# Cross-attention in a six-layer decoder kernel: two sequences moved to channels together, and the third head's scores issued after the sums over keys

## The chip, the core and the metric

The kernel runs on one core of one Trainium2 chip. The metric is the device time of one execution in microseconds (us); lower is better. The engines of the core are TensorE (PE, matrix products; PEld is its weight load), VectorE (DVE), ScalarE (ACT), GpSimd (POOL) and SyncE (SP, which issues transfers). Each engine works through its own instructions in program order and waits for the others at semaphores.

## The reference, cut to what matters

Two decoder blocks follow each other on `x` of shape (32, 64, 256), each of an attention, a cross-attention and a feed-forward layer, with a residual and a normalisation over the last axis after each. The change touches the cross-attention of the first block alone:

```python
# x1 = x, x2 = ctx: (32, 64, 256) = (B, C, L); H = 8 heads of D_HEAD = 8 channels
x1t, x2t = swapaxes(x1, 1, 2), swapaxes(x2, 1, 2)
proj = lambda x, W, b: (einsum('blc,dc->bld', x, W) + b).reshape(B, -1, H, D_HEAD).transpose(0, 2, 1, 3)
q, k, v = proj(x1t, Wq, bq), proj(x2t, Wk, bk), proj(x2t, Wv, bv)
scores = einsum('bhqd,bhkd->bhqk', q, k) / sqrt(8)
out = einsum('bhqk,bhkd->bhqd', softmax(scores, axis=-1), v)
out = swapaxes(out.transpose(0, 2, 1, 3).reshape(B, L, C), 1, 2)
x = layernorm(x + out)
```

So each of the 32 sequences has 256 positions, 64 channels and 8 heads of 8 channels, and all 256 x 256 scores of a head are needed.

## The kernel before

**Tiles and units.** The activations stay on the core in `X`, 16 tiles of 128 rows and 256 columns. A tile holds two sequences (`par` 0 and 1) with their 64 channels on 64 partitions each. The work is cut into 64 units: one sequence of one tile and one half of its heads (`half` 0 or 1, four heads). The four heads of a unit lie in four strips of 32 partitions. Two tiles make a turn of 8 units (`TURN_UNITS`); the first and the last turn are written out, and six turns between them run in a loop on every engine.

**The slot.** All engines are written in slots, one for each unit number `u` (`j` is its place in the turn), and in slot `u` they work on units of different age, so that four stages overlap:

- TensorE, in this order (function `slot`): transposed scores `scores_t` of heads 2 and 3 of unit u-2, mixed with the scores of heads 0 and 1 of unit u (`scores`, L582); the projection to queries and keys of unit u+2 (`project`, L661); the row maxima of unit u-1 spread over the queries (`max_rows`, L605); the scores of head 2 of unit u; the sums over keys of unit u-2 (`sum_keys`, L618), then `scores_t` of heads 0 and 1 of unit u-1 (L594) around the scores of head 3; every fourth slot the projection to values (`project_v`, L670); and last `to_channels` of unit u-2 (L632), which moves the unit's sums and denominators from head strips to the 64 channels of its sequence, into one half of the rows of `outp`.
- VectorE: `split_max` of unit u-1 (L823 and L824, which write the maxima as two bf16 parts into `maxw`), the maxima of heads 0 and 1 of unit u (`max_heads`, L813, 128x512 from PSUM), a quarter of a tile's reciprocals (L843), the addition of the maxima to the queries of unit u-1 (`add_max_rows`, L830, into `qm`), the maxima of heads 2 and 3, and in some slots work per tile: normalising by the denominators (L848), residual (L853), statistics (L80 to L94), applying them (L108), keeping the values (L836).
- ScalarE: the exponentials of heads 2 and 3 of unit u-2 (`exp_head`, L722), bias and bf16 part of the projection of unit u+2 (`biased` L700, `high_parts` L707), the copy of unit u-2's sums out of PSUM (`keep_sums`, L714, into `os_`), the exponentials of heads 0 and 1 of unit u-1; once a tile a copy of `outp` (`keep_output`, L729).
- GpSimd: two passes over the projection of unit u+2 (`stack`, L779 and L786), which make the operand `qks` of the scores.

**Two banks each.** The scores of a head go to one of two PSUM banks `sp_`, the transposed ones to one of two banks `tp`. So `scores(2)` waits until VectorE has read head 0's, `scores(3)` until it has read head 1's, `scores(0)` and `scores(1)` until the maxima of heads 2 and 3 of the unit before are done, and `scores_t(3)` until the exponential of head 1 is.

**Order of units.** Units count through the halves of one sequence first and then the other: `par, half = j // 2 % 2, j % 2`. `to_channels` runs in each slot with two matmuls (`k` = 0 for the sums, 1 for the denominators; each shows as two records in the trace, since its operands are f32), and a tile's four units accumulate into `outp`: the halves add up on the same 64 rows.

Of the kernel before, what the change touches and what calls it, by code (L numbers as in the profile page):

```python
# [28 lines left out]
P = 128  # L29
NB, S, D = 32, 64, 256  # L30
# [89 lines left out]
def wait_past(eng, sem, value):  # L120

    if not isinstance(value, int) or value > 0:
        eng.wait_ge(sem, value)
# [357 lines left out]
TURN_UNITS = 8  # L481
# [16 lines left out]
def cross_attention(nc, shared, X, aps, cross, ffn):  # L498
# [9 lines left out]
    with ctx:  # L508
        sb = lambda n, s, d=f32: ctx.enter_context(nc.sbuf_tensor(n, s, d))
# [3 lines left out]
        w_qk, w_v, bias_qk, lo_rows, bias_v, gather = cross.dst  # L513
# [9 lines left out]
        maxw = sb("b_maxw", [P, 2, QT, P], bf16)  # L523
        vs = sb("b_vs", [P, 2, QT, 2 * CH, STRIP])
        pt = sb("b_pt", [P, 2, HALF, QT, D])
        os_ = sb("b_os", [P, 2, D])
        oc = sb("b_oc", [P, 2, 2, D])
        rden = sb("b_rden", [P, D])
        onorm = sb("b_onorm", [P, D])
# [4 lines left out]
        projp, mp, pvp, outp = (pb("b_" + n) for n in ("projp", "mp", "pvp", "outp"))  # L534
# [8 lines left out]
        t_full, exped, pv_full, os_ready = (sem("b_" + n) for n in ("t_full", "exped", "pv_full", "os_ready"))  # L543
        lo_ready = sem("b_lo_ready")
        gathered, out_read, normed = sem("b_gathered"), sem("b_out_read"), sem("b_normed")
# [18 lines left out]
        @block.tensor  # L564
        def _(pe):
            def slot(i, j, first=False, drain=False, more=True):


                u = i * TURN_UNITS + j
                old1, old2 = not (first and j < 1), not (first and j < 2)  # L570
                if drain and j == 1:
                    old1 = False

                def scores(n):

                    if drain:
                        return
                    pe.wait_ge(stacked, u + 1)
                    wait_past(pe, maxed, u * HALF + (n - 1))
                    r = strip(n)  # L580
                    for qt in range(QT):
                        ins = nc.tensor.matmul(sp_[n % 2][:, qt * D:(qt + 1) * D], qks[r, j % 4, 0, qt * P:(qt + 1) * P],  # L582
                                               qks[r, j % 4, 1, :], start=True, stop=True)
                    ins.then_inc(s_full, 1)

                def scores_t(hh, ago):

                    if not (old1 if ago == 1 else old2):
                        return
                    pe.wait_ge(qm_ready, u - ago + 1)  # L590
                    wait_past(pe, exped, (u - ago) * HALF + (hh - 1))
                    r = strip(hh)
                    for kt in range(QT):
                        ins = nc.tensor.matmul(tp[hh % 2][:, kt * D:(kt + 1) * D], qks[r, (j - ago) % 4, 1, kt * P:(kt + 1) * P],  # L594
                                               qm[r, (j - ago) % 2, :], start=True, stop=True)
                    ins.then_inc(t_full, 1)

                def max_rows():

                    if not old1:  # L600
                        return
                    pe.wait_ge(maxw_ready, u)
                    wait_past(pe, v_kept, i * 2 + (j + 3) // 4)
                    for qt in range(QT):
                        ins = nc.tensor.matmul(mp[:, qt * P:(qt + 1) * P], maxw[:, (j - 1) % 2, qt, :],  # L605
                                               shared["identb"][:, :], start=True, stop=True)
                    ins.then_inc(m_full, 1)

                def sum_keys():

                    if not old2:
                        return
                    pe.wait_ge(exped, (u - 1) * HALF)
                    wait_past(pe, os_ready, u - 2)
                    par, half = (j - 2) // 2 % 2, (j - 2) % 2
                    for kt in range(QT):
                        for hh in range(HALF):
                            ins = nc.tensor.matmul(pvp[STRIP * hh:STRIP * (hh + 1), 0:D],  # L618
                                                   vs[:, (j - 2) // 4 % 2, kt, par * CH + half * HALF + hh, :],
                                                   pt[:, j % 2, hh, kt, :], start=(kt == 0), stop=(kt == QT - 1))  # L620
                    ins.then_inc(pv_full, 1)

                def to_channels():

                    if not old2:
                        return
                    pe.wait_ge(os_ready, u - 1)
                    par, half = (j - 2) // 2 % 2, (j - 2) % 2
                    if (j - 2) % 4 == 0:
                        wait_past(pe, out_read, i * 2 + (j - 2) // 4)  # L630
                    for k in range(2):
                        ins = nc.tensor.matmul(outp[S * par:S * (par + 1), k * D:(k + 1) * D], gather[:, half, k, :],  # L632
                                               os_[:, j % 2, :], start=(half == 0 and k == 0), stop=(half == 1 and k == 1))
                    ins.then_inc(gathered, 1)

                scores_t(2, 2)
                scores(0)
                scores_t(3, 2)
                scores(1)
                if not drain and more:  # L640
                    project(i, j + 2)
                max_rows()
                scores(2)
                sum_keys()
                scores_t(0, 1)
                scores(3)
                scores_t(1, 1)
                if not drain and j % 4 == 0:
                    project_v(i, j)
                to_channels()  # L650

            def project(i, j):

                u = i * TURN_UNITS + j
                par, half = j // 2 % 2, j % 2
                if j % 4 == 0:
                    pe.wait_ge(xs_ready, i * 2 + (j // 4 + 1))
                    pe.wait_ge(c_ld[j // 4 % 2], 16 * (i + (j // 8 + 1)))
                wait_past(pe, xf_ready, u)
                for k, src in enumerate((xs, cs)):  # L660
                    ins = nc.tensor.matmul(projp[:, k * D:(k + 1) * D], w_qk[:, par, k, half, :], src[:, j // 4 % 2, :],  # L661
                                           start=True, stop=True)
                ins.then_inc(proj_full, 1)

            def project_v(i, j):

                u = i * TURN_UNITS + j
                wait_past(pe, qm_ready, u)
                for lt in range(QT):
                    ins = nc.tensor.matmul(mp[:, D + lt * P:D + (lt + 1) * P], cs[:, j // 4 % 2, lt * P:(lt + 1) * P],  # L670
                                           w_v[:, :], start=True, stop=True)
                ins.then_inc(v_full, 1)

            cross.wait(pe)
            pe.wait_ge(consts, 3)
            project(0, 0)
            project(0, 1)
            for j in range(TURN_UNITS):
                slot(0, j, first=True)
            with pe.Fori(1, TURNS - 1) as i:  # L680
                for j in range(TURN_UNITS):
                    slot(i, j)
            for j in range(TURN_UNITS):
                slot(TURNS - 1, j, more=(j < TURN_UNITS - 2))
            slot(TURNS, 0, drain=True)
            slot(TURNS, 1, drain=True)

        @block.scalar
        def _(act):
# [4 lines left out]
            def biased(i, j):  # L694

                u = i * TURN_UNITS + j
                act.wait_ge(proj_full, u + 1)
                wait_past(act, stacked, u - 1)
                for k in range(2):
                    ins = nc.scalar.activation(xf[:, j % 2, k, :], projp[:, k * D:(k + 1) * D], ACT.Identity,  # L700
                                               bias=bias_qk[:, k, j % 2:j % 2 + 1], scale=1.0)
                ins.then_inc(xf_ready, 1)

            def high_parts(i, j):
# [5 lines left out]
            def keep_sums(i, j):  # L710
                u = i * TURN_UNITS + j
                act.wait_ge(pv_full, u + 1)
                wait_past(act, gathered, u - 1)
                nc.scalar.copy(os_[:, j % 2, :], pvp[:, 0:D]).then_inc(os_ready, 1)  # L714

            def exp_head(i, j, hh):

# [6 lines left out]

            def keep_output(t, par):

                act.wait_ge(gathered, 4 * (t + 1))
                wait_past(act, normed, t - 1)
                nc.scalar.copy(oc[:, par, :, :].rearrange("p k n -> p (k n)"), outp[:, :]).then_inc(out_read, 1)  # L729

# [16 lines left out]
            for j in range(2):  # L747
                biased(0, j)
                high_parts(0, j)
# [1266 lines left out]
```

## Time and profile before

| | |
|---|---|
| median of three runs | 1457.15 us (1454.36 to 1459.58) |
| profiled execution, its own time | 1462.68 us |
| its span in the trace | 1460.9 us |
| TensorE busy | 1126.8 us (77%) |
| VectorE busy | 969.8 us (66%) |
| ScalarE busy | 620.0 us (42%) |
| GpSimd busy | 600.6 us (41%) |

The profile is that of one execution; the span runs from the first to the last instruction of the program. Busy times are those of the whole span, over layers with different limits, so a single stage has to be cut out before its bound can be read. The cross-attention that the change touches runs from about 393 to 727 us. An idle time in the rows is that of the engine just before an instruction, and the name behind it is what ended it.

### The profile page before, as it was taken

The numbers are of one execution on the slowest core, as the hardware profiler recorded it, in microseconds if no ns is written. First come the engines' busy times: TensorE is split into PE (matmuls) and PEld (weight loads), VectorE is DVE, ScalarE is ACT, GpSimd is POOL, SyncE is SP. The second block draws the span as 40 slices with busy tenths as digits, with TensorE's granted clock in tenths as the row PEclk, the third lists the DMA queues.
The fourth block names the chain that finished last, engine by engine and source line by source line (L and its number), as shares of the span: only waits on it lengthen the run. The fifth ranks groups of instructions, "written<-read, shape, count | busy, mean of one in ns | idle before, by whom it ended". The sixth has DMA issues, their size and how long they took to land. (4 is left out here: it accounts for less than half of the span.)

```text
span 1460.9 us, 21533 instructions
## 1 busy us (share of the span) xinstructions
PE 1126.8 (77%) x6675; PEld 648.2 (44%) x6690; DVE 969.8 (66%) x1870; ACT 620.0 (42%) x1262; POOL 600.6 (41%) x551
## 2 busy tenths in 40 slices
PE   6999999999699999999736767478998211129995
PEld 2463654636444545444325555335555100015553
DVE  3426354363379999999768888568898588881223
ACT  3425334253278888887515556423434211101110
POOL 2314223142345544554137777434453355551000
PEclk9999999999789999999859999889999555559998
DMA  7000000000200000000030000000000000000001
GB/s 307 2 0 0 0 0 0 0 0 0 100 9 9 7 7 7 4 7 5 1 122 1 0 0 1 1 0 2 0 0 1 19 17 9 12 1 0 0 1 58
DMA packets 9742, 25.96 MB, mean 18 GB/s; under 512 B 1760, under 2 KB 4448, under 8 KB 8800
## 3 DMA queue, kind: packets, MB, share of 16 engines
q1 hardware_dynamic: 9120, 21.97, 4.1%
q10 hardware_dynamic: 576, 3.41, 0.6%
q8 instruction: 24, 0.39, 0.1%
q14 instruction: 22, 0.18, 0.0%
HBM read 23.28 MB, written 2.10 MB: 17 GB/s over the span
## 5 line engine op out<-in xcount | busy, mean ns | idle before, releaser
L813 DVE TENSOR_REDUCE b_nmax<-b_sp 128x2 f32<-128x512 f32 x256 | 169.0, 683 | 29.0 <-PE b_sp L582 28.1
L722 ACT ACTIVATE b_pt<-b_tp 128x512 f32<-128x512 f32 x256 | 139.1, 596 | 33.0 <-PE b_tp L594 32.6
L434 DVE TENSOR_TENSOR a_t<-a_proj,a_cosT 128x512 f32<-128x512 f32 x80 | 55.1, 689 | 114.6 <-ACT a_rot L370 114.3
L277 PE MATMUL a_proj<-a_xT,a_wq 128*128 x256 | 118.9, 602 | 0.0
L319 PE MATMUL a_accp<-a_wo,a_og 128*128 128x256 f32 x512 | 118.2, 384 | 0.0
L779 POOL TENSOR_TENSOR b_lo_part<-b_hi,b_xlo_rows 128x512 f32<-128x512 bf16 x64 | 67.2, 1050 | 109.0 <-ACT b_hi L707 109.0
L410 POOL TENSOR_TENSOR a_qr<-a_t 128x512 f32<-128x512 f32 x64 | 81.1, 1267 | 61.9 <-DVE a_t L435 61.9
L319 PEld LDWEIGHTS a_accp<-a_wo,a_og 128*128 128x128 f32 x512 | 95.3, 190 | 23.6 <-issue 12.0
L1625 PE MATMUL e_tp<-ident,e_xs 128*128 128x128 f32 x32 | 8.9, 433 | 109.4 <-POOL e_xs L1674 109.4
L582 PE MATMUL b_sp<-b_qks 32*128 32x256 bf16 x512 | 85.3, 279 | 8.6 <-DVE b_nmax L813 7.4
L786 POOL TENSOR_TENSOR b_qks<-b_lo_part,b_xf 128x512 bf16<-128x512 f32 x64 | 82.1, 1282 | 13.3 <-POOL b_lo_part L779 10.5
L369 ACT COPY a_rot<-a_proj 64x512 f32<-64x512 f32 x80 | 46.6, 582 | 83.7 <-PE a_proj L277 81.5
L383 ACT COPY a_og<-a_op 128x256 f32<-128x256 f32 x128 | 38.4, 387 | 96.8 <-PE a_op L309 96.7
L1158 POOL TENSOR_TENSOR c_h<-c_h 128x512 f32<-128x512 f32 x48 | 62.6, 1305 | 35.9 <-DVE c_h L1238 32.6
L1912 DVE SCALAR_TENSOR_TENSOR f_h<-f_up,f_zsc_in,f_ag 128x512 f32<-128x512 f32 (+1 forms) x24 | 17.8, 748 | 86.5 <-PE f_up L1808 83.9
L435 DVE TENSOR_TENSOR a_t<-a_rot,a_sinT 128x512 f32<-128x512 f32 x80 | 73.6, 920 | 0.0
L632 PE MATMUL b_outp<-b_os,b_xgather 128*64 128x256 f32 x256 | 71.7, 404 | 2.5 <-ACT b_os L714 2.1
L618 PE MATMUL b_pvp<-b_pt,b_vs 128*32 128x256 f32 x1024 | 71.9, 400 | 1.8 <-ACT b_pt L722 1.8
L277 PEld LDWEIGHTS a_proj<-a_xT,a_wq 128*128 128x128 f32 x256 | 46.7, 190 | 59.0 <-issue 57.4
L594 PE MATMUL b_tp<-b_qm,b_qks 32*128 32x256 bf16 x512 | 63.2, 276 | 0.8 <-ACT b_pt L722 0.7
L410 POOL TENSOR_TENSOR a_kr<-a_t 128x512 f32<-128x512 f32 x16 | 20.3, 1268 | 104.4 <-PE a_scp L297 57.9
L1159 POOL TENSOR_TENSOR c_h<-c_h 128x512 f32<-128x512 f32 x48 | 61.7, 1285 | 0.0
(249 smaller groups left out, 2610.2 us busy)
## 6 DMA issues: line engine op xcount, KB each, us to landing
a_wq<-in_wqT SPq DMA_DIRECT2D x4, 512.0 KB, 8.8
a_wo<-in_woT SPq DMA_DIRECT2D x1, 2048.0 KB, 13.9
X<-in_x SPq DMA_DIRECT2D x1, 2048.0 KB, 21.9
b_cs<-in_ctx SPq DMA_DIRECT2D x16, 128.0 KB, 2.1
e_v<-in_ctxT SPq DMA_DIRECT2D x8, 256.0 KB, 2.9
out<-X SPq DMA_DIRECT2D x1, 2048.0 KB, 7.0
a_xT<-in_xT SPq DMA_DIRECT2D x1, 1536.0 KB, 17.7
f_zq_in<-in_zq_in SPq DMA_DIRECT2D x1, 1408.0 KB, 7.1
```

The lines of the kernel that those rows point to most:

```text
L277: ins = nc.tensor.matmul(ps[:, :], w[:, kt, e0:e0 + DH], xT[:, kt, ds(i * ST_TOK, ST_TOK)], start=(kt == 0), stop=(kt == KT - 1))
L319: ins = nc.tensor.matmul(accp[t // 2][:, (t % 2) * D:(t % 2 + 1) * D], og[:, g % 2, hh, t * P:(t + 1) * P], wo[:, g * GROUP + hh, :], star ...
L410: nc.gpsimd.tensor_tensor(dst, t1[:, m % 2, :], t2[:, m % 2, :], ALU.add).then_inc(rope_done, 1)
L435: nc.vector.tensor_tensor(t2[:, m % 2, :], rot[:, m % 2, :], sinT[:, :], ALU.mult).then_inc(t_ready, 1)
L582: ins = nc.tensor.matmul(sp_[n % 2][:, qt * D:(qt + 1) * D], qks[r, j % 4, 0, qt * P:(qt + 1) * P], qks[r, j % 4, 1, :], start=True, stop= ...
L594: ins = nc.tensor.matmul(tp[hh % 2][:, kt * D:(kt + 1) * D], qks[r, (j - ago) % 4, 1, kt * P:(kt + 1) * P], qm[r, (j - ago) % 2, :], start ...
L618: ins = nc.tensor.matmul(pvp[STRIP * hh:STRIP * (hh + 1), 0:D], vs[:, (j - 2) // 4 % 2, kt, par * CH + half * HALF + hh, :], pt[:, j % 2, ...
L632: ins = nc.tensor.matmul(outp[S * par:S * (par + 1), k * D:(k + 1) * D], gather[:, half, k, :], os_[:, j % 2, :], start=(half == 0 and k = ...
L722: nc.scalar.activation(pt[:, j % 2, hh, :, :].rearrange("p k n -> p (k n)"), tp[hh % 2][:, :], ACT.Exp, scale=float(DC) ** -0.5).then_inc( ...
L779: nc.gpsimd.tensor_tensor(lo_part[:, j % 2, :, :], hi[:, j % 2, :, :], lo_rows[:, :].rearrange("p (k a) -> p k a", a=1).broadcast_to([P, 2 ...
L786: nc.gpsimd.tensor_tensor(qks[:, j % 4, :, :], lo_part[:, j % 2, :, :], xf[:, j % 2, :, :], ALU.add)\
L813: nc.vector.tensor_reduce(nmax[:, j % 2, n, :], sp_[n % 2][:, :].rearrange("p (q n) -> p q n", q=QT), AX.X, ALU.max, negate=True).then_inc ...
```

## The change

Units are ordered so that both sequences of a tile go through one half of the heads before either goes on to the other: `half` and `par` change places. `to_channels` then runs in every second slot only, for two units at once, with four matmuls: for each `k` one into the rows of sequence 0 and one into those of sequence 1. The buffer of sums `os_` has four places instead of two, and the counts that `keep_sums`, `to_channels` and `keep_output` wait for are those of pairs. The bias column follows the new order. Apart from that, `scores(2)` moves in TensorE's order from before `sum_keys` to behind it.

```diff
-        os_ = sb("b_os", [P, 2, D])
+        os_ = sb("b_os", [P, 4, D])
...
-                    par, half = (j - 2) // 2 % 2, (j - 2) % 2
+                    half, par = (j - 2) // 2 % 2, (j - 2) % 2
                     for kt in range(QT):
...
                 def to_channels():
 
-                    if not old2:
+                    if not old2 or j % 2 == 0:
                         return
                     pe.wait_ge(os_ready, u - 1)
-                    par, half = (j - 2) // 2 % 2, (j - 2) % 2
-                    if (j - 2) % 4 == 0:
-                        wait_past(pe, out_read, i * 2 + (j - 2) // 4)
+                    half = (j - 2) // 2 % 2
+                    if half == 0:
+                        wait_past(pe, out_read, i * 2 + (j - 3) // 4)
                     for k in range(2):
-                        ins = nc.tensor.matmul(outp[S * par:S * (par + 1), k * D:(k + 1) * D], gather[:, half, k, :],
-                                               os_[:, j % 2, :], start=(half == 0 and k == 0), stop=(half == 1 and k == 1))
+                        for par in range(2):
+                            ins = nc.tensor.matmul(outp[S * par:S * (par + 1), k * D:(k + 1) * D], gather[:, half, k, :],
+                                                   os_[:, (j - 3 + par) % 4, :], start=(half == 0 and k == 0), stop=(half == 1 and k == 1))
                     ins.then_inc(gathered, 1)
...
                 max_rows()
+                sum_keys()
                 scores(2)
-                sum_keys()
                 scores_t(0, 1)
                 scores(3)
                 scores_t(1, 1)
...
-                par, half = j // 2 % 2, j % 2
+                half, par = j // 2 % 2, j % 2
...
-                                               bias=bias_qk[:, k, j % 2:j % 2 + 1], scale=1.0)
+                                               bias=bias_qk[:, k, j // 2 % 2:j // 2 % 2 + 1], scale=1.0)
...
-                wait_past(act, gathered, u - 1)
-                nc.scalar.copy(os_[:, j % 2, :], pvp[:, 0:D]).then_inc(os_ready, 1)
+                wait_past(act, gathered, i * (TURN_UNITS // 2) + (j // 2 - 1))
+                nc.scalar.copy(os_[:, j % 4, :], pvp[:, 0:D]).then_inc(os_ready, 1)
...
-                act.wait_ge(gathered, 4 * (t + 1))
+                act.wait_ge(gathered, 2 * (t + 1))
```

## Rows read from the trace of the kernel before

**Rows 1.** The page, part 1: busy us, share of span, instructions by engine.

```profile
PE 1126.8 (77%) x6675; PEld 648.2 (44%) x6690; DVE 969.8 (66%) x1870; ACT 620.0 (42%) x1262; POOL 600.6 (41%) x551
```

**Rows 2.** Stretch: us, busy PE, PEld, DVE, ACT, POOL (instructions), TensorE's clock, DMA.

```profile
514.54:554.03 39.49, 37.77 (x346) 19.78 (x344) 37.55 (x79) 32.03 (x66) 20.50 (x20) 1.00 0.02 7
```

**Rows 3.** Waits, 478 to 646 us: waiter, releaser, us in total, times, longest.

```profile
DVE b_nmax L813 <- PE b_sp L582: 5.0, 13, 0.4
...
DVE b_vs L836 <- PE b_mp L670: 0.8, 5, 0.2
```

**Rows 4.** Groups by line, 478 to 646 us: busy us, mean ns, idle before.

```profile
L618 PE MATMUL b_pvp<-b_pt,b_vs 128*32 128x256 f32 x548 | 36.8, 385 | 0.0
L632 PE MATMUL b_outp<-b_os,b_xgather 128*64 128x256 f32 x136 | 36.6, 392 | 1.0 <-ACT b_os L714 0.8
...
L824 DVE TENSOR_TENSOR b_maxw<-b_nmax,b_maxw 128x8 bf16<-128x8 f32 x34 | 18.3, 538 | 1.2
...
L823 DVE CAST b_maxw<-b_nmax 128x8 bf16<-128x8 f32 x34 | 15.5, 457 | 0.4
```

**Rows 5.** Timeline of VectorE: start us, duration us, line, operation, tiles, count.

```profile
529.17 1.15 DVE L823 CAST b_maxw<-b_nmax 128x8 bf16<-128x8 f32 x1
530.36 0.20 DVE L824 TENSOR_TENSOR b_maxw<-b_nmax,b_maxw 128x8 bf16<-128x8 f32 x1
...
532.40 1.34 DVE L813 TENSOR_REDUCE b_nmax<-b_sp 128x2 f32<-128x512 f32 x2
533.78 0.18 DVE L823 CAST b_maxw<-b_nmax 128x8 bf16<-128x8 f32 x1
534.00 0.19 DVE L824 TENSOR_TENSOR b_maxw<-b_nmax,b_maxw 128x8 bf16<-128x8 f32 x1
```

**Rows 6.** Timeline of GpSimd, in the same slots.

```profile
529.01 1.27 POOL L786 TENSOR_TENSOR b_qks<-b_lo_part,b_xf 128x512 bf16<-128x512 f32 x1 [0.25 <-POOL b_lo_part L779]
...
534.04 1.27 POOL L786 TENSOR_TENSOR b_qks<-b_lo_part,b_xf 128x512 bf16<-128x512 f32 x1 [0.25 <-POOL b_lo_part L779]
```

**Rows 7.** Timeline of TensorE, from one projection over the next to the third.

```profile
524.99 0.70 PE L661 MATMUL b_projp<-b_xs,b_xw_qk 128*128 128x256 f32 x2
...
530.02 0.70 PE L661 MATMUL b_projp<-b_xs,b_xw_qk 128*128 128x256 f32 x2
...
530.99 0.28 PE L605 MATMUL b_mp<-identb,b_maxw 128*128 128x128 bf16 x2
531.21 0.39 PE L582 MATMUL b_sp<-b_qks 32*128 32x256 bf16 x2
531.52 1.07 PE L618 MATMUL b_pvp<-b_pt,b_vs 128*32 128x256 f32 x16
532.54 0.28 PE L594 MATMUL b_tp<-b_qm,b_qks 32*128 32x256 bf16 x1
...
533.09 1.08 PE L632 MATMUL b_outp<-b_os,b_xgather 128*64 128x256 f32 x4
...
534.62 0.70 PE L661 MATMUL b_projp<-b_xs,b_xw_qk 128*128 128x256 f32 x2
```

**Rows 8.** Timeline of ScalarE, in the slot that begins at 530.02.

```profile
531.19 0.84 ACT L700 ACTIVATE b_xf<-b_projp,b_xbias_qk 128x256 f32<-128x256 f32 x2 [0.19 <-PE b_projp L661]
...
532.66 0.37 ACT L714 COPY b_os<-b_pvp 128x256 f32<-128x256 f32 x1
532.97 1.09 ACT L722 ACTIVATE b_pt<-b_tp 128x512 f32<-128x512 f32 x2
```

**Rows 9.** Stretches of the last turn; columns as in rows 2.

```profile
682.30:686.10 3.80, 2.57 (x18) 1.22 (x16) 3.77 (x8) 3.14 (x7) 1.14 (x2) 1.00 0.00 0
686.10:689.50 3.40, 3.40 (x26) 1.25 (x25) 2.32 (x6) 1.17 (x3) 2.23 (x2) 0.50 0.03 7
```

**Rows 10.** Timeline of TensorE in the last turn: two projections.

```profile
683.29 0.70 PE L661 MATMUL b_projp<-b_xs,b_xw_qk 128*128 128x256 f32 x2
...
690.40 0.70 PE L661 MATMUL b_projp<-b_xs,b_xw_qk 128*128 128x256 f32 x2
```

## The prediction, made before the changed kernel ran

> **What bounds the kernel now.** I read the page's busy shares first [rows 1]: TensorE is busy 77% of the span, but that is an average over six layers, and the change touches one of them, cross-attention. So I cut that stage out of the trace. It is a loop of turns of eight slots, and one turn, 514.54 to 554.03 us, lasts 39.49 us [rows 2]: TensorE is busy for 37.77 of it, VectorE for 37.55, ScalarE for 32.03, at full clock. Two engines at 95% cannot be told apart by shares, so next comes the table of waits over 168 us, four and a quarter turns [rows 3]: VectorE waits for TensorE's scores 5.0 us and for its V projection 0.8 us, 5.8/4.25 = 1.36 us a turn. The rest of its 1.94 idle us a turn are gaps of some 0.04 us between dependent instructions of its own. So VectorE is the bound, and 1.36 us a turn is what a faster TensorE can give back to it.
>
> VectorE's time is not all work. The groups by line [rows 4] give two tiny instructions, L823 and L824 (128x8), a mean of 457 and 538 ns; the timeline shows them at 0.18 and 0.19 us where nothing is in the way [rows 5]. The surplus, 0.62 us a unit or 5.0 us a turn, is a stall behind GpSimd: L823 starts at 529.17 and ends at 530.32, 0.04 us after GpSimd's L786 (529.01 + 1.27 = 530.28) [rows 5, 6]. VectorE's own work is then 37.55 - 5.0 = 32.6 us a turn.
>
> A third pace is a chain through ScalarE. In the slot that begins with the projection at 530.02 [rows 7], ScalarE adds the biases at +1.17, copies the sums at +2.64, starts the exponentials of heads 0 and 1 at +2.95 and ends them at +4.04 [rows 8]; the next projection starts at 534.62, 0.56 us behind them, since scores_t(3), scores(1) and the projection stand in that order in TensorE's queue. That slot is 4.60 us long. TensorE's own sequence, which ends with to_channels from 533.09 to 534.17, is as long, by chance. The slot before it, 524.99 to 530.02, took 5.03 us [rows 7]: there a VectorE stall and TensorE's sequence add up.
>
> **The change, part by part.** *to_channels in pairs.* Before, 4 matmul records a slot take 1.08 us (533.09 to 534.17) [rows 7]. After, 8 records stand in every second slot, with the two sequences in separate column halves. The nearest row is L618: 16 records of 385 ns mean, in four column strips, take 1.02 us (531.52 to 532.54) [rows 4, 7], so four run side by side. By that row the pair costs 1.08 us; one after the other it would cost 1.08 + 4 x 0.23 = 2.00 us (0.23 is one L632 record at its pace, a third of 1.08 - 0.39 [rows 4, 7]). I take 1.08. TensorE sheds 1.08 us in each of 32 slots, 35 us in all. As a saving of time it counts only where TensorE is last. In the slot at 530.02 it is not: exponentials (534.06) and to_channels (534.17) end together, and without the latter the former still hold the next projection. I bound that slot's gain at 0 to 1.08 us and take 0.
>
> The Trainium skill, "TensorEngine Tiling (Array Packing)", section Performance Considerations, says that tiling speeds up TensorE but not the evacuation of PSUM. By TensorE's sum the change would give 35 us; by that rule alone nothing.
>
> *Third head's scores behind the sums.* scores(2) moves from before sum_keys to behind it. It then runs together with heads 0, 3 and 1 in four row strips, and the 0.31 us that it takes alone (531.21 to 531.52) [rows 7] leave TensorE's path. The sums come that much earlier, and a late first maximum no longer holds them up. The price: VectorE's third maximum gets its input only behind the projection (0.97), the maxima of rows (0.22), the sums (1.02) and its own scores (0.39), at projection + 2.6, and the fourth, one maximum of 0.6 later, starts at +3.2 at the earliest. By its own pace VectorE reaches the fourth 2.49 us after the end of L824 (530.56 to 533.05, the second of the pair at 532.40) [rows 5]. L824 ends 0.54 us into the slot shown, +3.03, so there the move would cost 0.17 us; in a slot that L786 has held up, L824 ends about 1 us in (next part), +3.5, and the move costs 0. I take 0; the far bound is 0.17 in each of eight slots, 1.4 a turn.
>
> *Order of units, bias column, counts, four buffers for the sums.* The number of projections, biases and copies is the same, the columns are as wide, and no transfer is moved. The copy of the sums now waits for a pair that left a slot or more earlier, so nothing queues behind it on ScalarE; the copy of the output waits for the end of to_channels in the same slot as before. Cost 0; the bound above is one 0.37 us copy a slot (532.66) [rows 8].
>
> *The stall behind GpSimd.* This cost the change moves without touching its lines. L786 starts 4.02 us behind its slot's projection and ends at +5.29 (534.04, 535.31) [rows 6]. The slot at 530.02 escaped it: L823 at 533.78 and L824 at 534.00 were just ahead of 534.04 [rows 5, 6]. With the fourth maximum at +3.2 or later and L823 0.73 behind it, L823 comes at +3.9 or later and L824 0.22 after that can't pass any more. A caught L823 lets L824 end at projection + 5.29 + 0.04 + 0.23 = +5.56; the fourth maximum follows by 2.49, and the next projection by about 1.1 (the maximum's 0.69, a handshake of 0.06, the scores' 0.3). That is a loop over two slots, 9.15 us: 4.57 a slot, of which 3.63 are VectorE's bare work (2.49 + 0.73 + 0.41) and 0.94 stall. Eight bare slots would stall 7.5 us. But a turn also holds 32.6 - 8 x 3.63 = 3.6 us of work per tile (residual, statistics, normalising, V), which makes L823 arrive later and takes the place of stall: if all of it does, 3.9 us of stall remain, if none, 7.5. Most of that work lies in the slot of the statistics, which can take the place of one stall only; so I take a value between, 5.1, as good as unchanged.
>
> **The sum.** Own work 32.6 + stall 5.1 + gaps of its own 0.5 (1.94 - 1.36 = 0.58 now) = 38.2, rounded, against 39.49; put as a difference, the 1.36 us of waits go and the stall stays. ScalarE's floor, 8 x 4.60 = 36.8, lies below. Six turns in the loop and the first give 7 x 1.36 = 9.5 us; the last turn has other work on VectorE between its maxima, and I give it nothing. The profiled execution took 1462.68 us (span 1460.9) and would take 1453.2; it lies 5.5 us above the median of the three runs, 1457.15, from which the same sum gives 1447.6.
>
> **Rivals.** 0.3%, about what a measurement of this kernel can tell from no change, is 4.4 us.
>
> *TensorE's clock falls (the other side).* In a slot without to_channels TensorE is idle from about +2.65, the end of its scores, until the exponential of head 0 has ended at +3.55. In the last turn of before it was busy only 2.57 of 3.80 us (682.3 to 686.1) at 2.4 GHz, and in the stretch behind that the granted clock was 0.50, 1.2 GHz [rows 9]. That slot, 683.29 to 690.40, took 7.11 us, 2.1 more than the stalled slot of 5.03 [rows 7, 10]. Slots 2 and 6 of each turn (0 and 4 have the V projection there) are at risk, 14 in seven turns. The gain is gone with the fifth fall (9.5/2.1 = 4.5); all fourteen give 1447.6 + 29 = 1477, half of them 1462. Against it: the loop's clock is 1.00 now [rows 2], and the work in a turn stays. Chance 0.13.
>
> *The other engines take it all.* If the stall grows from 5.0 to 6.4 us a turn, the time stays at 1457, within 4.4; ScalarE's evacuation, which paces the slot of 4.60 already, may hold some stalled slots too. For it: the one slot that escaped L786 is now caught. Chance 0.22. At the bound of 7.5 us the turn is 40.6, 1.1 longer, and the time 1465; chance 0.05.
>
> *The column halves don't run together.* to_channels would end at +3.07 + 2.00 = +5.1 and every odd slot last about 5.5, 0.8 longer than in the forecast: 4 x 0.8 - 1.36 = +1.8 a turn, 1470. L618's row speaks against it. Chance 0.04.
>
> *Stalls vanish.* With other arrival times L823 and L824 could miss L786; ScalarE's chain then sets 36.8 us, 2.7 less a turn, 1438. Chance 0.08.
>
> **Chances and range.** The forecast has 0.48, with its own range 1440 to 1453. Faster: 0.48 + 0.08 = 0.56; same 0.22; slower 0.13 + 0.05 + 0.04 = 0.22. The range runs from 1434 (stalls gone, and a first turn that gains more) to 1464 (half of the clock's falls); more falls, the full stall and serial halves lie outside, about 0.14, and some 0.03 below.
>
> **What would show it.** Right: turns of 37.6 to 38.5 us; VectorE's waits for scores near zero; L823 and L824 together at 0.9 to 1.1 us mean; the 8 records of to_channels within 1.1 us; the slots of 4.60 unchanged and those above 5 shortened. Wrong: a granted clock below 1.00 in the loop; stalls above 6.4 us a turn; exponentials of heads 0 and 1 that end later than +4.1.

## The result, and the profile after

The changed kernel takes 1466.96 us (median of six runs, 1464.46 to 1470.87), the kernel before 1455.11 in the runs beside it: a ratio of 1.0081, with a 95% interval of 1.0063 to 1.0099. It is 0.8% slower; 1447.6 was forecast, and the range ended at 1464. The profiled execution took 1465.99 us (span 1464.2).

Lines of the changed kernel from L632 on stand one number higher than in the rows of before. Its busy shares answer to [rows 1] and again average over six layers, so they say nothing of one stage:

```profile
PE 1121.2 (77%) x6675; PEld 645.3 (44%) x6690; DVE 968.5 (66%) x1870; ACT 622.4 (43%) x1262; POOL 600.9 (41%) x551
```

The stretches of the changed kernel do, one for each of five turns of the loop, cut at the projections that begin them (columns as in [rows 2]):

```profile
478.07:517.30 39.23, 36.00 (x349) 19.25 (x345) 37.67 (x79) 32.16 (x66) 19.53 (x19) 1.00 0.02 7
517.30:559.81 42.51, 38.21 (x346) 19.88 (x344) 38.28 (x79) 32.45 (x66) 21.37 (x20) 0.92 0.02 6
559.81:601.18 41.37, 38.20 (x348) 20.07 (x345) 37.65 (x79) 32.23 (x67) 20.43 (x19) 0.92 0.02 6
601.18:643.01 41.83, 38.49 (x345) 19.35 (x344) 36.95 (x79) 32.70 (x67) 20.46 (x19) 0.92 0.02 6
643.01:683.75 40.74, 37.58 (x346) 19.85 (x345) 37.79 (x78) 32.06 (x67) 19.82 (x19) 0.96 0.02 6
```

One turn lasts 39.23 us at full clock. The other four last 40.7 to 42.5, and in each the granted clock is below 1.00, which it was not in [rows 2]. Over the six turns of the loop (the first of them, 434.78 to 478.07, had 10.2 us at the lower level, 1.2 GHz) TensorE's clock fell to that level seven times, for 34 us in all. Such a stretch is called a fall below. The six turns take 248.97 us against 236.92 before, 12.05 more; the first turn of the stage takes 2.3 less, the last with all that follows up to the last normalised tile 0.3 more, and the stage, from its first projection to that tile, 356.0 against 346.0. What follows the stage varies from 719 to 729 us between the profiles of this study, with kernels that are alike there, so below the turns stand beside the ratios.

Three stretches of the changed kernel show one fall, in the slots that begin at 547.32 and 553.18; they answer to [rows 9]:

```profile
548.00:552.20 4.20, 2.79 (x32) 1.16 (x31) 4.05 (x13) 3.20 (x8) 3.39 (x4) 1.00 0.00 0
552.20:559.20 7.00, 7.00 (x46) 3.32 (x44) 4.53 (x9) 4.31 (x9) 4.52 (x5) 0.51 0.00 0
559.20:561.00 1.80, 1.80 (x18) 1.00 (x14) 1.76 (x6) 1.09 (x2) 0.23 (x1) 1.00 0.00 0
```

Its timeline of TensorE around that fall (in brackets the idle time before an instruction, and what ended it):

```profile
550.89 0.28 PE L594 MATMUL b_tp<-b_qm,b_qks 32*128 32x256 bf16 x1 [0.33 <-DVE b_qm L831]
...
552.06 0.37 PE L594 MATMUL b_tp<-b_qm,b_qks 32*128 32x256 bf16 x2 [0.58 <-ACT b_pt L723]
...
553.18 1.22 PE L662 MATMUL b_projp<-b_xs,b_xw_qk 128*128 128x256 f32 x2
...
555.40 1.94 PE L618 MATMUL b_pvp<-b_pt,b_vs 128*32 128x256 f32 x16
...
557.83 1.72 PE L633 MATMUL b_outp<-b_os,b_xgather 128*64 128x256 f32 x8
...
559.81 0.70 PE L662 MATMUL b_projp<-b_xs,b_xw_qk 128*128 128x256 f32 x2
```

The slot that begins at 547.32 has j = 6: neither a V projection nor to_channels. TensorE is busy for 2.79 of 4.20 us at 2.4 GHz, and idle at 551.5 to 552.1, where to_channels stood before, until the exponential has ended. Then it gets 1.2 GHz: the projection takes 1.22 us instead of 0.70, the sums 1.94 instead of 1.07, and the slot behind, 553.18 to 559.81, 6.63 us where the same slot takes 4.39 in the turn at full clock (478.07).

The changed kernel's waits of VectorE and groups by line, from 478 to 646 us, answer to [rows 3, 4]:

```profile
DVE b_nmax L814 <- PE b_sp L582: 10.2, 11, 2.0
...
DVE b_vs L837 <- PE b_mp L671: 0.7, 4, 0.2
```

```profile
L633 PE MATMUL b_outp<-b_os,b_xgather 128*64 128x256 f32 x128 | 18.5, 413 | 0.6 <-ACT b_os L715 0.3
L824 DVE CAST b_maxw<-b_nmax 128x8 bf16<-128x8 f32 x33 | 16.7, 506 | 0.4
...
L825 DVE TENSOR_TENSOR b_maxw<-b_nmax,b_maxw 128x8 bf16<-128x8 f32 x33 | 12.6, 381 | 1.1
...
L849 DVE TENSOR_TENSOR b_onorm<-b_oc,b_rden 128x256 f32<-128x256 f32 x8 | 4.4, 549 | 0.0
```

The forecast wanted the waits for scores near zero; they have doubled (5.0 before), with single ones of 2.0 us, in the slow slots. to_channels is busy for half of its former time (36.6 before). Its eight records at 525.80 take 1.08 us at full clock, as forecast.

A second loss has nothing to do with the clock. Two short timelines of before, VectorE and GpSimd in the slot that begins at 520.42:

```profile
522.49 0.68 DVE L813 TENSOR_REDUCE b_nmax<-b_sp 128x2 f32<-128x512 f32 x1
523.09 0.42 DVE L848 TENSOR_TENSOR b_onorm<-b_oc,b_rden 128x256 f32<-128x256 f32 x1
...
524.81 1.16 DVE L824 TENSOR_TENSOR b_maxw<-b_nmax,b_maxw 128x8 bf16<-128x8 f32 x1
```

```profile
523.23 1.17 POOL L779 TENSOR_TENSOR b_lo_part<-b_hi,b_xlo_rows 128x512 f32<-128x512 bf16 x1 [3.32 <-ACT b_hi L707]
```

The same slot of the changed kernel, which begins at 522.74 and runs at full clock:

```profile
525.34 0.69 DVE L814 TENSOR_REDUCE b_nmax<-b_sp 128x2 f32<-128x512 f32 x1 [0.47 <-PE b_sp L582]
525.95 0.92 DVE L849 TENSOR_TENSOR b_onorm<-b_oc,b_rden 128x256 f32<-128x256 f32 x1
526.80 0.68 DVE L814 TENSOR_REDUCE b_nmax<-b_sp 128x2 f32<-128x512 f32 x1
...
528.93 0.19 DVE L825 TENSOR_TENSOR b_maxw<-b_nmax,b_maxw 128x8 bf16<-128x8 f32 x1
```

```profile
525.55 1.04 POOL L780 TENSOR_TENSOR b_lo_part<-b_hi,b_xlo_rows 128x512 f32<-128x512 bf16 x1 [2.88 <-ACT b_hi L708]
```

Before, the normalisation started 0.14 us ahead of GpSimd's first pass and took 0.42 us. With the third maximum at projection + 2.60 (+2.07 before) it starts 0.40 us behind that pass and takes 0.92, and the slot lasts 5.18 us instead of 4.58.

### The profile page after: what moved, and what is told of

The parts are those of the page before. It is cut to its first block and busy times, and to the rows that moved or that the text cites. A ratio compares the mean times of both kernels' runs of the same rounds, so it can differ in the third digit from the quotient of the medians.

```text
span 1464.2 us, 21531 instructions
## 1 busy us (share of the span) xinstructions
PE 1121.2 (77%) x6675; PEld 645.3 (44%) x6690; DVE 968.5 (66%) x1870; ACT 622.4 (43%) x1262; POOL 600.9 (41%) x551
## 5 line engine op out<-in xcount | busy, mean ns | idle before, releaser
L594 PE MATMUL b_tp<-b_qm,b_qks 32*128 32x256 bf16 x512 | 78.4, 283 | 21.1 <-ACT b_pt L723 11.4
L582 PE MATMUL b_sp<-b_qks 32*128 32x256 bf16 x512 | 90.5, 288 | 1.6 <-POOL b_qks L787 1.0
L618 PE MATMUL b_pvp<-b_pt,b_vs 128*32 128x256 f32 x1024 | 76.8, 422 | 1.6 <-ACT b_pt L723 1.6
L701 ACT ACTIVATE b_xf<-b_projp,b_xbias_qk 128x256 f32<-128x256 f32 x128 | 53.8, 471 | 37.7 <-PE b_projp L662 36.6
```

## The experiments

Slots are counted 0 to 7 through a turn, from projection to projection. At full clock a turn of before has slots of 5.90, 4.58, 5.03, 4.60, 4.81, 4.58, 5.55, 4.47 = 39.52 us. Stall means the time by which L823 and L824 exceed 0.18 us each. Ratios are to the kernel before on the same chip, with 95% intervals; the turns are from each kernel's profile, which is one execution.

**1. The pairs without the move.** The changed kernel, but `scores(2)` ahead of the sums again:

```diff
-                sum_keys()
                 scores(2)
+                sum_keys()
```

> The changed kernel with the third head's scores back in front of the sums; to_channels stays in pairs. Clock theory (the loss comes from TensorE's clock, which falls after the idle stretch of the slots without to_channels): those slots are still idle behind the scores, only 0.3 us shorter, so the granted clock falls in the loop's turns as in the changed kernel (turns at 0.92 to 0.96) and the time is 1458 to 1468 us. Rival (the loss comes from the third head's scores, which reach VectorE later): the clock does not matter, the time falls back to 1446 to 1455.

Measured: 1.0085 (1.0063 to 1.0107). Its stretches:

```profile
475.10:514.21 39.11, 35.73 (x347) 18.66 (x345) 37.34 (x79) 32.00 (x66) 20.66 (x20) 1.00 0.02 7
514.21:555.89 41.68, 38.40 (x347) 19.50 (x345) 37.72 (x79) 32.19 (x66) 20.65 (x20) 0.92 0.02 6
```

The pairs alone bring the falls, three in six turns, each 6.8 us long, from the end of slot 2 or 6 on (5.44, then 6.92 for the slot behind). Without a fall the turn is 39.11, 0.41 shorter than before. The ratio is larger than these three falls make it: the mean granted clock of the profiled execution is 0.894, that of the five others 0.887 to 0.889, so those probably had more of them.

**2. The move without the pairs.** The kernel before, with the two lines swapped as in the change.

> The kernel before with the third head's scores behind the sums; to_channels stays in every slot. Clock theory: TensorE keeps its work in each slot, the clock stays 1.00 in the loop, and the time is 1448 to 1457, no slower than before (the slot of 5.90 us, in which TensorE comes last, loses about 0.3). Rival (the third head's scores): the fourth maximum can't start before 3.2 us in every slot, L824 and L823 always meet GpSimd, and the time is 1460 to 1468.

Measured: 1.0067 (1.0046 to 1.0088), every turn of the loop at full clock:

```profile
517.32:558.43 41.11, 37.92 (x346) 19.98 (x344) 38.13 (x79) 32.04 (x66) 20.45 (x20) 1.00 0.02 6
```

Slots 6.02, 5.18, 5.27, 4.49, 5.33, 4.74, 5.70, 4.38: the move costs 1.6 us a turn. Stall falls from 5.1 to 3.8, but normalising, residual and applying the statistics now exceed their plain time by about 2 us (0.2 before), and VectorE waits 8.4 us for scores (5.0 before, [rows 3]).

**3. TensorE kept busy in every second slot.** The changed kernel, with two more matmuls into the free bank of the projection in the slots that have lost to_channels. They compute nothing that is used; the output is unchanged.

```diff
+                def fill():
+                    if drain or not more or j % 2 == 1:
+                        return
+                    pe.wait_ge(xf_ready, u + 3)
+                    for k in range(2):
+                        nc.tensor.matmul(projp[0:S, 0:D], gather[:, 0, k, :], w_qk[:, 0, 0, :, :].rearrange("p a b -> p (a b)"),
+                                         start=True, stop=True)
...
+                fill()
```

> The changed kernel with two more matmuls at the end of each even slot, of the shape of the two that to_channels lost there (128x64 by 256 columns), from constants into a PSUM region that nothing reads before it is overwritten; the output is not changed by them. Clock theory: TensorE does as much as before, the granted clock of the loop's turns is 1.00, each turn takes 39.0 to 39.5 us as the one undisturbed turn of the changed kernel does (39.23), and the time is 1450 to 1457. Rival (the scores' place, or stalls on VectorE): more work on TensorE helps nothing, 1465 to 1472.

Measured: 1.0059 (1.0036 to 1.0082). The clock is 1.00 through the loop, but the turns are not the 39.0 to 39.5 expected: behind a first one of 40.7 they take 41.0 to 41.3, as in experiment 2 (5.94, 5.18, 5.30, 4.49, 5.34, 4.73, 5.73, 4.38): in slots 0 and 4 the filler takes back, beside the V projection, what the pairs had given there.

**4. Row maxima added first.** The kernel before, with `add_max_rows` ahead of the reciprocals on VectorE, to shorten the way from split_max to the next projection.

```diff
+                if old1:
+                    add_max_rows(i, j - 1)
...
-                if old1:
-                    add_max_rows(i, j - 1)
```

> The kernel before with one exchange on VectorE: the addition of the row maxima to the queries (L830) before the quarter of the reciprocals instead of behind it. Theory of the chain that the prediction missed (end of L824 to L830, 1.9 us, to the scores of head 0, the exponentials of heads 0 and 1, the next projection, 4.06 us in all): L830 ends 0.46 us earlier, so the slots that this chain sets (5.03 and 5.55 us) lose up to 0.46 each, a turn 0.6 to 1.2 us, and the time is 1446 to 1452. Rival (the chain over the fourth maximum, 3.6 us, as predicted, or TensorE): nothing moves, 1453 to 1458.

Measured: 1.0000 (0.9983 to 1.0017). Slot 0 went from 5.90 to 5.55; slots 2 and 6, which were to gain too, are unchanged (5.06, 5.54). This missed: there TensorE's own order, with `scores(2)` waiting for the first maximum, is as long as the way through `qm`.

**5. The filler in slots 2 and 6 alone.** As experiment 3 with `j % 4 != 2`, on the whole change.

> The changed kernel with two filling matmuls (constants, 128x64 by 256 columns) in slots 2 and 6 of each turn alone, the two in which the clock fell; slots 0 and 4, which have the projection to values, stay unfilled. Clock theory: the granted clock is 1.00 in the loop, each turn takes what the changed kernel's one undisturbed turn took (39.2 us), and the time is 1452 to 1458, no slower than before. Rival (the scores' place costs 1.6 us a turn whatever the clock, as in the order-only kernel): turns of 41 us, 1463 to 1468.

Measured: 1.0010 (0.9997 to 1.0024). One of its turns, and its waits from 478 to 646 us:

```profile
513.69:553.77 40.08, 36.92 (x356) 19.75 (x353) 38.05 (x79) 32.16 (x66) 20.47 (x20) 1.00 0.02 7
```

```profile
DVE b_nmax L824 <- PE b_sp L582: 4.9, 13, 0.5
...
DVE b_vs L847 <- PE b_mp L681: 1.4, 9, 0.2
```

No fall in the loop, six turns in 240.19 us instead of 248.97. More work for TensorE made the kernel faster by 8.8 us in the loop. Of the 12.05 us that the loop had lost, 3.27 remain. The stage takes 345.96, that of before, but only because its first turn came out 2.6 shorter (38.76 against 41.35); that turn varies from 38.3 to 41.8 between the profiles. The turns are 40.1 (5.46, 5.19, 5.27, 4.50, 4.90, 4.73, 5.67, 4.38), not the 39.2 expected: I had read that from the changed kernel's turn at 478.07, whose slot 0 of 4.61 came out of the late slot ahead of it.

**6. The pairs alone, with that filler.**

> The pairs-only kernel (third head's scores in front of the sums, as before the change) with the same filling in slots 2 and 6. Clock theory: no falls, every turn takes the 39.1 us of its undisturbed turns, and the time is 1451 to 1456: the pairs alone are worth some 2 us when the clock holds. Rival (the pairs cost something besides the clock): turns above 39.5, 1458 to 1468.

Measured: 0.9999 (0.9986 to 1.0012):

```profile
515.48:554.58 39.10, 36.98 (x356) 19.45 (x353) 37.41 (x79) 32.00 (x66) 20.67 (x20) 1.00 0.02 7
```

5.26, 4.61, 5.20, 4.58, 4.58, 4.82, 5.59, 4.46: the 39.11 of experiment 1, without its falls (one turn, with a slot 1 of 5.19, took 39.78). Against before, slots 0 and 4 give 0.64 and 0.23 us; slots 2 and 5 take back 0.17 and 0.24.

**7. Normalising behind the fourth maximum.** Experiment 2, with one more move, on VectorE: away from GpSimd's first pass.

```diff
-                if done and 3 in quarters:
-                    normalize(t, par, inverted)
...
+                if done and 3 in quarters:
+                    normalize(t, par, inverted)
```

> The order-only kernel with the normalisation by the denominators (L848) behind the fourth maximum instead of between the third and the fourth. Theory of the port (the third maximum comes 0.5 us later, so L848, which has two SBUF inputs, starts behind GpSimd's L779 instead of ahead of it, waits for it, and delays the fourth maximum): the slot of 5.18 us goes to 4.5 to 4.7, turns from 41.1 to about 40.3, and the time is 1457 to 1462. Rival (the late scores alone, or TensorE's order, lengthen that slot): it stays at 5.1 to 5.2 and the time at 1463 to 1467.

Measured: 1.0078 (1.0061 to 1.0096). Slot 1 is back at 4.59, so meeting GpSimd was what made it long; but slots 2 and 6 grow to 5.9 and 6.2, and the turn is 41.4. In one turn, of 42.7, the clock fell within slot 6, with to_channels in every slot. The time moved and was not won.

**8. Experiment 6 with the row maxima first**, as in 4.

> The pairs-only kernel with filling in slots 2 and 6, and with L830 (the addition of the row maxima) before the reciprocals on VectorE. With the clock held and to_channels out of the even slots, the chain end of L824 - L830 - scores of head 0 - exponentials of heads 0 and 1 - next projection (4.06 us) is the last one in the stalled slots; L830 0.46 us earlier shortens them: turns of 38.0 to 38.7, 1445 to 1451, faster than both kernels. Rival (the chain over the fourth maximum, or GpSimd's stall, takes its place): turns as without the exchange, 39.1, 1451 to 1456.

Measured: 1.0013 (1.0001 to 1.0024), turns of 39.77. The gain expected did not come: slot 1 is 5.18 (4.58 to 4.61 in experiment 6), and VectorE's work per tile takes 1.4 us a turn above its plain time (0.2 in the turn of experiment 6 shown).

**9. Half the filler**, one matmul in slots 2 and 6 (`range(1)`).

> The changed kernel with one filling matmul instead of two in slots 2 and 6. Clock theory: between the changed kernel (falls in five of six turns of the loop) and the full filling (none): either fewer falls, or none if half is enough; stretches at 1.2 GHz in the loop's turns 0 to 20 us in place of 34, ratio to the kernel before 1.000 to 1.006, and every turn without a fall at 40.1 us as with the full filling. Rival (the filling helps by delaying the scores behind it, not by the clock): turns without a fall differ from 40.1.

Measured: 1.0021 (1.0006 to 1.0036). No fall in the loop, turns of 40.0 to 40.1; one in the last turn. Two records a slot, 0.64 us where to_channels took 1.08, hold the clock in the loop.

**10. The stall taken away.** The kernel before, with the first maximum ahead of `split_max`, so that L823 and L824 come behind GpSimd's pass.

```diff
+                if not drain:
+                    max_heads(i, j, 0)
...
-                    max_heads(i, j, 0)
```

> The kernel before with one exchange on VectorE: the first maximum of the next unit before L823 and L824 instead of behind them. Port theory (VectorE stands still 5.0 us a turn behind GpSimd at these two lines): VectorE does 0.6 us of work while GpSimd's L786 runs, the stall at L823 and L824 falls to 1 to 3 us a turn, turns from 39.5 to 37.5 to 38.8, and the time is 0.3 to 0.8% below before. Rival (TensorE and ScalarE set the slots, and the stall is hidden behind them): the stall falls, the turns stay within 0.3 us of 39.5.

Measured: 1.0123 (1.0103 to 1.0144). Groups by line, waits and a stretch of this kernel:

```profile
L824 DVE TENSOR_TENSOR b_maxw<-b_nmax,b_maxw 128x8 bf16<-128x8 f32 x32 | 9.8, 306 | 1.1
...
L823 DVE CAST b_maxw<-b_nmax 128x8 bf16<-128x8 f32 x33 | 6.4, 195 | 0.0
```

```profile
DVE b_nmax L813 <- PE b_sp L582: 22.0, 31, 2.0
```

```profile
561.14:602.54 41.40, 37.47 (x345) 18.25 (x345) 35.72 (x79) 32.25 (x66) 20.49 (x20) 1.00 0.02 6
```

Four of the five us of stall at these two lines are gone, VectorE is busy 1.8 us a turn less, and the turn is 1.9 longer: the time is in the waits for scores. Slots 1 and 6 have 1.4 of the 1.9. Slot 1 went from 4.58 to 5.19: normalising, residual and applying the statistics now exceed their plain time by about 2 us a turn (0.2 before). In slot 6 (5.55 before, 6.35 now) L824 meets GpSimd's first pass, and TensorE waits for it:

```profile
551.64 1.04 POOL L779 TENSOR_TENSOR b_lo_part<-b_hi,b_xlo_rows 128x512 f32<-128x512 bf16 x1
551.65 1.08 DVE L824 TENSOR_TENSOR b_maxw<-b_nmax,b_maxw 128x8 bf16<-128x8 f32 x1
...
552.79 0.29 PE L605 MATMUL b_mp<-identb,b_maxw 128*128 128x128 bf16 x2 [1.60 <-DVE b_maxw L824]
```

So the sum of the stall does not set the turn; where a stall lies, and when split_max ends, counts. In four of the six turns the clock falls as well, within slot 6, which then takes 7.3 to 8.3 us (6.35 to 6.38 where the clock holds), although to_channels runs in every slot.

**11. The same on experiment 6.**

> The pairs-only kernel with filling in slots 2 and 6, and the first maximum before L823 and L824 as in the run above. Port theory: with to_channels out of the even slots TensorE no longer comes last there, so the shorter stall counts in more slots: turns of 36.8 (ScalarE's chain of 4.6 us in each) to 38.3, 0.5 to 1.2% below before. Rival (TensorE and ScalarE set the slots): turns of 38.8 to 39.2 as in the pairs-only kernel, and the time within 0.3% of before.

Measured: 1.0064 (1.0047 to 1.0082). Turns of 39.6 to 40.1 at full clock with slot 6 at 6.4, and of 41.2 to 42.5 with falls within slot 6, in spite of the filler: TensorE waits 1.62 us for L835 there, the second line of split_max.

**12. `scores(2)` between the halves of the sums.** The kernel before, with the sums in two parts of 128 keys:

```diff
+                sum_keys(0)
                 scores(2)
-                sum_keys()
+                sum_keys(1)
```

> The order-only kernel with the third head's scores in the middle of the sums over keys (behind the first 128 keys) instead of behind all of them; the clock stays at 1.00. Theory of the late third maximum (it costs 1.6 us a turn because the third and fourth maxima wait for their scores, and what stands behind them then meets GpSimd): the scores come 0.5 us earlier, the slot of 5.18 us returns to 4.6 to 4.8, VectorE's waits for scores fall from 8.4 us (in 168 us) to 4 to 6, turns from 41.1 to 39.5 to 40.3, and the time is 0 to 0.4% above before. Rival (the sums standing ahead of the scores at all, or the loss of the one slot that escapes GpSimd): turns of 40.8 to 41.3 and 0.5 to 0.9% above before.

Measured: 1.0046 (1.0026 to 1.0066). VectorE's waits for scores are down to 2.1 us, yet the turns are 40.7 (41.1 in experiment 2). In one, of 40.0 us, the normalisation at 525.40 met no stall (0.42 us, slot 1 of 4.79 instead of 5.18). The late third maximum is thus a part of what the move costs, and meeting GpSimd about 0.7 us; in experiment 2 slots 0 and 4, 0.12 and 0.52 us longer than before, account for most of the rest. What makes those two long, I only argue: `scores_t(0)` waits for `qm` there with the V projection and to_channels behind it. No run takes it away alone.

## Why the prediction was wrong

**What failed first: the weight of the rival.** "TensorE's clock falls" got 0.13, and it is what happened: in the places named (slots 2 and 6), by the mechanism named (idle between scores and exponential where to_channels stood), and as often as its middle case, seven falls, though that number is one execution's and the case counted seven turns, not six. Experiment 5 shows it: TensorE's time put back in these two slots removes the falls and with them 8.8 of the 12.05 us that the loop lost. The argument against it was that the clock is 1.00 now and the work in a turn stays. The work did not stay where the idle time is, and the fall in the last turn of before [rows 9], with to_channels in every slot, already said how near the edge this stage is; experiments 7 and 10 have falls with to_channels in every slot too. The low clock of the first turn of before is another matter:

```profile
382.40:387.70 5.30, 0.00 (x0) 0.01 (x1) 1.27 (x4) 1.28 (x1) 3.59 (x5) 0.50 0.51 175
...
394.40:413.00 18.60, 17.88 (x84) 8.91 (x83) 11.61 (x23) 8.82 (x18) 9.86 (x9) 0.50 0.05 19
```

It was low, with TensorE idle, before the stage's first projection at 387.72, and stayed so until 413; from there to the end of the turn it is 1.00. So nothing fell there. Why 1.2 GHz lasted through 18.60 us with TensorE busy for 17.88 of them is open. The Trainium skill, "TensorE: Matmul & The Clock Gate", section "Part 1: The HAM clock gate", calls the slow clock the default and activity what releases it; the rows of 548 to 561 us agree (2.79 of 4.20 us busy, then 0.51; 7.00 of 7.00 busy, then 1.00), and experiments 3, 5 and 9 show it from the other side; the 18.60 us of the first turn fit it less well.

**The price of a fall** was 2.1 us; it measured 8.8/7 = 1.25 in the changed kernel and, by the loops of experiments 1 and 6, (242.9 - 235.7)/3 = 2.4 for the longer falls of the pairs alone. The 2.1 came from setting a slot of the last turn, 7.11, against a slot of the loop, 5.03; without a fall that slot of the last turn takes 6.05 to 6.06 in experiments 1 and 6, so about 1.1 of it was the fall. The slot behind the fall loses about as much as forecast (6.63 instead of 4.38), but the next turn's slot 0 gives 1.0 back (4.45 instead of 5.46).

**The sum failed without the clock too.** It said 38.2 a turn (with 0.5 for gaps that the rows make 0.58); experiment 5 has 40.1. Its first term, work and stall, was near: 37.7 forecast, 38.05 busy. The step that failed is "the 1.36 us of waits go": VectorE's idle time is 40.08 - 38.05 = 2.03 us (1.94 before), and it waits for scores as long as before. VectorE was taken for the bound because it was busy for 95%; experiment 10 refutes that, as 1.8 us less of busy VectorE made the turn 1.9 longer. What holds the turn instead is argued, not shown: a loop through three engines, of split_max, the maxima of rows, `qm`, `scores_t`, the exponentials, the scores behind them and the projection. With `qm` ended 0.4 us earlier slot 0 alone became shorter (experiment 4), and on the pairs no slot by more than 0.03 us (experiment 8), so it can't be this loop by itself in every slot.

**The loop over two slots** was costed by its shorter branch, 2.49 to the fourth maximum and 1.1 to the next projection, 3.59. It takes 4.07: in the changed kernel L825 ends at 529.13 and the next projection starts at 533.20. The same stood in [rows 7] and in the row of L824 above: 524.81 + 1.16 = 525.97 to 530.02, 4.05. One subtraction would have shown it.

**The third head's scores** were costed at 0, with a far bound of 1.4 a turn. Alone the move costs 1.6 (experiment 2), beside the pairs 40.1 - 39.1 = 1.0 (experiments 5 and 6), so the 0 in the sum was 1.0 too low. The third maximum comes at projection + 2.60, as worked out. What was left out is what stands behind it on VectorE in slot 1: a normalisation that passed GpSimd by 0.14 us and no longer does, 0.6 us.

**to_channels in pairs** takes 1.08 us for eight records: right. It was to give nothing in the slot of 4.60 and did (4.58). Its gain of 0.41 a turn lies in slots 0 and 4, where it no longer follows the V projection. The Trainium skill, "TensorEngine Tiling (Array Packing)", section Performance Considerations, had it that tiling doesn't speed up the evacuation of PSUM; 0.41 us a turn, where to_channels sheds 4.3, fits that, but no run shows that the evacuation is what holds the rest.

**The stall behind GpSimd** was to stay at 5.1. At L823 and L824 it fell to 3.75 (experiment 5) and about 2 came up in the work per tile: 5.8 together, against 5.05 + 0.2. The size was nearly right, the place wrong.

**The other rivals.** The halves do run together and the stalls did not vanish. "The other engines take it all" describes the change without its falls: 1.0010 in experiment 5.

**Left open.** Why the clock fell behind seven of the loop's twelve slots 2 and 6 and not the others; why it stayed low so long in the first turn; what sets each slot at full clock; and, as said, slots 0 and 4 of the move. No kernel here is faster than the one before: the best, experiments 4 and 6, stand at 1.0000 and 0.9999.

## What to carry to other kernels

Before time is taken from TensorE in a stage where it waits for others, look for the places in that stage, the last turn too, where the granted clock falls, and at what TensorE did just ahead of them: where it falls already, work that fills a gap may be worth more than its removal, and two matmuls whose result is not used can test it. A low clock that began ahead of the stage is no such sign. Do not take the busiest engine for the bound: subtract the starts along the chain between two repetitions, through all engines, and see whether the busy time or the chain adds up to the slot. When a step comes later, look at what stands behind it on its engine and by how little that passes the next contention.

## What was not expected of the hardware

Unloading TensorE lowered its clock: with 36.92 us busy a turn in experiment 5 it is granted 1.00, and with the two fillers' work taken out the same kernel falls to 1.2 GHz and is busy for 37.6 to 38.5 us of longer turns. Filler of two records in two of eight slots was enough in the loop (experiment 9), but four were not where TensorE had waited 1.62 us in one piece (slot 6 of experiment 11).
